# Joining the first layer's output stage and the next linear stage of a graph network, and a new split of the edge weighing

**Trace summary.** The page is one execution under the profiler, slowest core; times in us unless marked ns, Lnnn a source line. Parts: engine busy times, 40 slices in busy tenths (PEclk is TensorE's granted clock), DMA queues, the critical chain, the costliest instruction groups (busy, mean ns, idle before and its releaser), DMA issues. The chain is left out here.

```text
span 2766.3 us, 31946 instructions
## 1 busy us (share of the span) xinstructions
PE 2075.4 (75%) x7670; PEld 1435.3 (52%) x7670; DVE 1607.4 (58%) x3265; ACT 1059.0 (38%) x2743; POOL 1666.3 (60%) x1833
## 2 busy tenths in 40 slices
PE   1544444454379986759999999996769999999985
PEld 1333333343257775326666666663436666666654
DVE  9311111011046655728888888887348888888876
ACT  0122222222200001415555555554336555555553
POOL 3366666676610012348888888864648888888842
PEclk9766665667689998879999999998879999999998
DMA  3244343343378861234444444450334444444442
GB/s 89 67 106 103 106 105 99 97 104 99 80 220 258 266 194 48 77 83 111 113 113 125 111 112 114 113 110 31 88 78 113 113 114 114 113 112 112 113 90 94
DMA packets 208604, 311.77 MB, mean 113 GB/s; under 512 B 33380, under 2 KB 167526, under 8 KB 208455
## 3 DMA queue, kind: packets, MB, share of 16 engines
q0 software_dynamic: 64512, 171.82, 23.4%
q1 hardware_dynamic: 143783, 138.05, 19.1%
q10 hardware_dynamic: 160, 0.20, 0.0%
HBM read 243.75 MB, written 72.66 MB: 114 GB/s over the span
## 5 line engine op out<-in xcount | busy, mean ns | idle before, releaser
L1066 POOL DMA_INDIRECT gath<-gather_table,SRCI x880 | 847.6, 963 | 250.4 <-issue 217.7
L601 POOL DMA_INDIRECT rows_by_src<-gath,node x440 | 434.7, 988 | 229.0 <-issue 125.2
L572 PE MATMUL p_expd<-X,OHT 128*128 x880 | 309.8, 520 | 318.8 <-ACT gath L585 151.2
L1116 PE MATMUL p_sums<-gath,OH 128*128 128x272 f32 x1760 | 471.4, 407 | 57.3 <-issue 18.5
L1085 PE MATMUL p_expd<-gath,ident 128*128 128x512 f32 x880 | 433.6, 616 | 87.3 <-DVE work L1144 42.9
L572 PEld LDWEIGHTS p_expd<-X,OHT 128*128 128x128 f32 x880 | 223.7, 264 | 401.8 <-issue 358.8
L1089 PE MATMUL p_expd<-node,OHT 128*128 x1760 | 420.2, 382 | 0.0
L1116 PEld LDWEIGHTS p_sums<-gath,OH 128*128 128x128 f32 x1760 | 320.5, 192 | 181.6 <-issue 82.9
L1089 PEld LDWEIGHTS p_expd<-node,OHT 128*128 128x128 f32 x1760 | 338.7, 192 | 144.6 <-issue 109.3
L1144 DVE SCALAR_TENSOR_TENSOR work<-p_expd,VEC 128x512 f32<-128x512 f32 x440 | 282.1, 682 | 200.8 <-PE p_expd L1089 96.3
L585 ACT ACTIVATE gath<-p_expd,node 128x256 f32<-128x256 f32 x440 | 170.9, 478 | 491.5 <-remote 339.7
(11 more groups left out here) (276 smaller groups left out, 2231.2 us busy)
## 6 DMA issues: line engine op xcount, KB each, us to landing
gath<-rows_by_src SPq DMA_DIRECT2D x122, 514.0 KB
LBC<-local_rows SPq DMA_DIRECT2D x330, 128.0 KB
gath<-gather_table,SRCI POOLq DMA_INDIRECT x880
rows_by_src<-gath,node POOLq DMA_INDIRECT x440
gather_table<-gath SPq DMA_DIRECT2D x50, 132.0 KB
node<-gather_table SPq DMA_DIRECT2D x2, 3200.0 KB, 11.7
x<-X SPq DMA_DIRECT2D x5, 640.0 KB
X<-in_x SPq DMA_DIRECT2D x1, 3072.0 KB
```

Source lines behind the costliest of these rows:

```text
L572: ins = pe.matmul(expd[q % 2][:, g // 2, (g % 2) * D:(g % 2 + 1) * D], OHT[:, q % 2, g * P:(g + 1) * P], Xv[:, bass.ds(tiles[g // 2], 1), ...
L601: pool.indirect_dma_start(sup_d[:, :], bass.IndirectOffsetOnAxis(POSI[:, i:i + 1], 0), U[:, q % 4, g, :], None, bounds_check=EP - 1, oob_i ...
L1066: pool.indirect_dma_start(ROWS[:, i % (RING * G), 0:XW], None, tab_d[:, :], bass.IndirectOffsetOnAxis(SRCI[:, i:i + 1], 0)).then_inc(gathe ...
L1116: ins = pe.matmul(sums[k][:, 0:RW], OH[:, a % 2, g, :], slots(a, g, g + 1)[:, 0, :], start=(g % 2 == 0), stop=(g % 2 == 1))
```

**Timings so far.**

| what | value |
|---|---|
| median of 3 runs (lowest, highest) | 2771.21 us (2766.91, 2771.88) |
| the profiled execution: its time, its span in the trace | 2768.15 us, 2766.3 us |
| 1021.9 to 1107.2 us, first linear stage: busy PE, DVE, ACT, POOL | 56.09, 40.64, 16.43, 23.00 us |
| 1107.2 to 1182.0 us, second linear stage and the start of the loop: busy PE, DVE, ACT, POOL | 58.71, 50.69, 36.69, 28.75 us |
| 1300 to 1760 us, inside the first edge loop: busy PE, DVE, ACT, POOL | 442.90, 381.50, 267.86, 376.17 us; granted clock 1.00 |
| VectorE's weighing of two slots in that stretch (L1023) | x76, 678 ns each |
| small logit product in the stage after the first layer (L1511) | 12.7 us for 25 tiles |

**Computes.**

```python
support = segment_sum(edge_weight[:, None] * x[dst], src, N)     # first layer: rows gathered by dst, added by src
h = concatenate([x, support], axis=1)                            # N x 512
x = layernorm(x + relu(h @ W + b))                               # W is 512 x 256
emb = x
for Wl, Wr, att, b in two_layers:                                # GATv2 with 8 heads of 32
    xl, xr = emb @ Wl, emb @ Wr                                  # both N x 256
    score = einsum(leaky_relu(xl[src] + xr[dst], 0.2), att)      # per edge and head; each node also has a self edge
    ex = exp(score - segment_max(score, dst)[dst])
    tmp = segment_sum(ex / segment_sum(ex, dst)[dst] * xl[src], dst) + b
    emb = emb + gelu(tmp)
out = layernorm(x + emb)
```

**Change tried.** The first half of the first linear product, x times the upper 256 rows of W, plus the bias, is worked out in the scatter stage, one tile in every third group from group 34 on, and kept in SBUF. The weights of both linear stages are loaded there too, and `WA`, the product of Wl with the attention vector, is made there. The two linear stages become one: eight tiles of the rest of the first product (`h`) run ahead, then the second product (`o`) of a tile and the first product of the tile eight later take turns; the layer norm is made in six parts, and the logits come from TensorE (`psum_l`) in place of VectorE. In the edge loops GpSimd weighs two slots of even groups and one slot of odd ones, VectorE the rest. The diff, cut to its core:

```diff
@@ scatter stage
+            def linear_at(q):
+                t, left = divmod(q - 34, 3)
+                return t if left == 0 and 0 <= t < NT else None
 sync:
+                        if q == 8:
...
 vector:
+                        if q == 20:
+                            own_weights()
+                        t = linear_at(q - 2)
+                        if t is not None:
+                            dve.wait_ge(x_prod, t + 1)
+                            dve.tensor_tensor(FIRST_PART[:, t, :], turn[t % 2][:, 0:D], VEC[:, 0, :], ALU.add).then_inc(x_added, 1)
 tensor:
+                        t = linear_at(q)
+                        if t is not None:
...
+                            for k in range(2):
+                                ins = pe.transpose(low[:, k * P:(k + 1) * P], Xv[:, t, k * P:(k + 1) * P], ident[:, :])
+                            ins.then_inc(x_turned, 1)
+                        t = linear_at(q - 2)
+                        if t is not None:
+                            pe.wait_ge(x_flat, t + 1)
...
+                            for k in range(2):
+                                ins = pe.matmul(turn[t % 2][:, 0:D], XT0[:, k * P:(k + 1) * P], W0S[:, k * D:(k + 1) * D], start=(k == 0), stop=(k == 1))
+                            ins.then_inc(x_prod, 1)
 scalar:
+                        t = linear_at(q)
+                        if t is not None:
+                            act.wait_ge(x_turned, t + 1)
+                            if t:
+                                act.wait_ge(x_prod, t)
+                            act.activation(XT0, low[:, 0:D], ACT.Copy).then_inc(x_flat, 1)
@@ the two linear stages (the code before is in the section above)
+            BORDER = (0, 4, 8, 12, 16, 20, 25)
+            LEAD = BORDER[2]
+            DEEP = 6
+            order = [("h", t) for t in range(LEAD)]
+            for t in range(NT):
+                order += [("o", t)] + ([("h", t + LEAD)] if t + LEAD < NT else [])
+            roots = {order.index(("h", BORDER[k + 1] - 1)) + 2: k for k in range(PARTS)}
 gpsimd:
+                    for t in range(NT):
+                        pool.wait_ge(rows_copied, t + 1)
+                        if t >= DEEP:
+                            pool.wait_ge(self_ready, t - DEEP + 1)
+                        pool.tensor_tensor(ZR[:, t % DEEP, :, 0:C], heads(LR[:, t % DEEP, 0, 0:D]), heads(LR[:, t % DEEP, 1, 0:D]),
+                                           ALU.add).then_inc(z_ready, 1)
+                        pool.tensor_copy(TARGET[:, t, :], LR[:, t % DEEP, 1, 0:D]).then_inc(target_copied, 1)
...
 scalar:
+                    evacuate(*order[0])
+                    for i, (kind, t) in enumerate(order):
+                        if i in roots:
...
+                        if i + 1 < len(order):
+                            evacuate(*order[i + 1])
+                        if kind == "o":
+                            rows(t)
 tensor:
+                    transpose(*order[0])
+                    for i, (kind, t) in enumerate(order):
+                        pe.wait_ge(flat_s if kind == "h" else flat_x, t + 1)
+                        if i + 1 < len(order):
+                            transpose(*order[i + 1])
+                        if kind == "h":
+                            if t >= 2:
+                                pe.wait_ge(plus, t - 1)
+                            for k in range(2):
+                                ins = pe.matmul(psum_h[t % 2][:, 0:D], XTS[:, t % 2, k * P:(k + 1) * P], W0S[:, (k + 2) * D:(k + 3) * D],
+                                                start=(k == 0), stop=(k == 1))
+                            ins.then_inc(prod_h, 1)
+                        else:
+                            if t >= 2:
+                                pe.wait_ge(lin_copied, t - 1)
+                            for k in range(2):
+                                pe.matmul(psum_o[t % 2][:, :], XTX[:, t % 2, k * P:(k + 1) * P], WB[:, 2 * k * D:2 * (k + 1) * D],
+                                          start=(k == 0), stop=(k == 1))
+                            for k in range(2):
+                                ins = pe.matmul(psum_l[t % 2][:, 0:H], XTX[:, t % 2, k * P:(k + 1) * P], WA[:, k, :],
+                                                start=(k == 0), stop=(k == 1))
+                            ins.then_inc(prod_o, 1)
 vector:
+                    for i, (kind, t) in enumerate(order):
+                        if kind == "h":
+                            hidden(t)
+                        if i in roots:
+                            normalize(roots[i])
+                        if kind == "o" and t >= 2:
+                            tile(t - 2)
@@ edge loop of both layers
+                def by_pool_first(q):
+                    return 2 - q % 2
-                                weigh(pool, a, 0, 2, slots(a, 0, 2)[:, :, D:XW]).then_inc(by_pool, 1)
+                                weigh(pool, a, 0, by_pool_first(a), slots(a, 0, by_pool_first(a))[:, :, D:XW]).then_inc(by_pool, 1)
-                                weigh(dve, a, 2, G, ...).then_inc(by_dve, 1)
+                                weigh(dve, a, by_pool_first(a), G, ...).then_inc(by_dve, 1)
```

More of the change, by code:

```diff
@@ L168, in build @@
         T = work[:, 2 * G * D:].rearrange("p (s w) -> p s w", s=2)
+        WB = sb("WB", [P, 4 * D], FP32)
+        VEC = sb("VEC", [P, 3, D], FP32)
+        STATS = sb("STATS", [P, NT, 8], FP32)
+        MOM = sb("MOM", [P, NT, 2], FP32)
+        RSTD = sb("RSTD", [P, NT, 2], FP32)
+        x1_d = dram("x1", [NP, D], FP32)
+        X1 = gath[:, 0:NT * D].rearrange("p (t d) -> p t d", d=D)
+        WA = sb("WA", [P, 2 * H], FP32)[:, :].rearrange("p (k h) -> p k h", k=2)
+        W0S = work[:, 4 * D:8 * D]
+        FIRST_PART = gath[:, 4 * G * UW:4 * G * UW + NT * D].rearrange("p (t d) -> p t d", d=D)
         ctx, sem, ps = stage()
@@ L681, in _ @@
                     visits(pe, one)
[L684 to L710, removed]
-        XT = gath[:, 8 * D:12 * D].rearrange("p (s w) -> p s w", s=2)
[L713 to L730, removed]
@@ L732, in build @@
+        XT = gath[:, 8 * D:12 * D].rearrange("p (s w) -> p s w", s=2)
         ctx, sem, ps = stage()
         with ctx:
[L734 to L738, removed]
@@ L739, in build @@
-            O = work[:, 0:2 * D].rearrange("p (s d) -> p s d", s=2)
+            psum_s, psum_x = ps("s", [P, 512]), ps("x", [P, 512])
+            psum_h, psum_o, psum_l = [[ps(f"{n}{k}", [P, 512]) for k in range(2)] for n in "hol"]
+            BORDER = (0, 4, 8, 12, 16, 20, 25)
+            PARTS = len(BORDER) - 1
+            LEAD = BORDER[2]
[3 more added lines that the diff above has]
+                order += [("o", t)] + ([("h", t + LEAD)] if t + LEAD < NT else [])
@@ new lines, in build @@
+            O = work[:, 0:2 * D].rearrange("p (s d) -> p s d", s=2)
+            turned_s, turned_x, flat_s, flat_x, prod_h, prod_o = (
+                sem("turned_s"), sem("turned_x"), sem("flat_s"), sem("flat_x"), sem("prod_h"), sem("prod_o"))
+            chain, plus, moments, rooted, normed, stored = (
+                sem("chain"), sem("plus"), sem("moments"), sem("rooted"), sem("normed"), sem("stored"))
+            rows_copied, lin_copied, z_ready, target_copied, weighted, self_ready = (
+                sem("rows_copied"), sem("lin_copied"), sem("z_ready"), sem("target_copied"), sem("weighted"), sem("self_ready"))
@@ L740, in build, with span, heads @@
+            rows_stored = [sem(f"rows_stored{k}") for k in range(DEEP)]
+            def span(k):
+                return slice(BORDER[k], BORDER[k + 1])
+            def heads(a):
+                return a.rearrange("p (h c) -> p h c", c=C)
             with nc.Block() as block:
@@ L743, in _ @@
                 def _(sp):
[L744 to L748, removed]
@@ L749, in _ @@
-                    sp.wait_ge(stored, 16 * PIECES)
+                    done = 0
+                    for t in range(NT):
+                        if done < PARTS and t == max(0, BORDER[done + 1] - 6):
+                            sp.wait_ge(normed, done + 1)
+                            sp.dma_start(x1_d[:, :].rearrange("(t p) d -> p t d", p=P)[:, span(done)], Xv[:, span(done)]).then_inc(stored, 16)
+                            done += 1
+                        sp.wait_ge(lin_copied, t + 1)
+                        sp.dma_start(tab_d[P * t:P * t + P, :], LR[:, t % DEEP, 0, 0:XW]).then_inc(rows_stored[t % DEEP], 16)
@@ L751, in _ @@
+                    sp.wait_ge(stored, 16 * PARTS)
+                    for s in range(DEEP):
+                        sp.wait_ge(rows_stored[s], 16 * len(range(s, NT, DEEP)))
                 @block.gpsimd
                 def _(pool):
[L754 to L758, removed]
@@ L759, in _ @@
-                    lagged(pool, one, 0)
+                    CLEAR = {18: slice(0, 9), 20: slice(9, 17), 22: slice(17, NT)}
+                    for t in range(NT):
+                        pool.wait_ge(rows_copied, t + 1)
```

(67 more changed lines are left out.)

165 lines of the change are left out of this document (45 added, 120 removed).

**Effect.** Change in run time: +5.3%.

The changed kernel is slower, where the prediction said faster:

| | before | after |
|---|---|---|
| median of 10 runs each (lowest, highest) | 2770.02 us (2757.0, 2773.44) | 2913.38 us (2900.26, 2934.27) |
| ratio, 95% interval | | 1.0529 [1.0501, 1.0558] |
| profiled execution: its time, its span | 2768.15, 2766.3 us | 2921.92, 2920.1 us |
| TensorE's mean granted clock over the span | 0.882 | 0.874 |

The account below looks back on a forecast made before the run. It took GpSimd, never at rest, to bound the edge loop, with TensorE next after some 0.2 us a group. 2771 us less 30 for the linear stages and 27 for the loops gave 2714 us, range 2690 to 2743.

Parts of the forecast that it names:

- The linear stages give 30 us: Linear stages between scatter stage and first edge loop: joining them cuts 145.5 us to 115, a gain of 30 us.
- The x half in the scatter stage costs nothing: Scatter stage: the moved x half adds nothing, since GpSimd's DMA issue runs without pause and ScalarE is a group ahead.
- GpSimd never rests: Edge loops of both layers: gathers and weighings fill GpSimd's 460 us; one slot less saves at most 50 us, counted 27.
- VectorE takes about 0.34 us more in odd groups: Edge loops: VectorE, busy 381.5 of 460 us, takes about 0.34 us more in odd groups for its third slot.
- The strongest way to the other side: Edge loops and scatter: VectorE's third slot costs 37 us, the x half 50, against 30 gained: 2828 us; slower given 0.03.
- TensorE limits after another 0.2 us a group: Edge loops: TensorE is busy 442.9 of 460 us, so only some 0.2 us a group is free before it limits.

**Why the prediction was wrong.**

The forecast was 2714 us and faster; the change measured 2913.38 us, 5.3% slower. **The main cause is the new split of the weighing: GpSimd's shorter round lets it run ahead to the point where it must wait for the exponents, and the edge loop, in step before the change, stretches from 24.05 to 27.9 and 27.3 us for a chunk of four groups.** With the split alone put back the kernel took 2729.77 us; with the split kept and GpSimd's round filled up again by a multiplication that nobody needs it took 2711.43 us.

Point by point:

- *The linear stages give 30 us.* Right in direction, too small in size. From its first transposes to the first load of the loop the joined stage took 99.7 us, where I had 115. The two stages that it replaces kept TensorE busy for 106.9 of 144.7 us at a granted clock of 0.88, the joined one for 89.7 of 99.7 at 1.00. That part gained 45 us. The sums that I used, 122.3 us of TensorE before and 103 after, add the busy times of groups of matmuls that overlap in the record, and so count some time twice.
- *The x half in the scatter stage costs nothing, as GpSimd issues there without pause.* Off by up to 14 us, and the reason was misread: in the kernel before GpSimd stops 20 times in this stage for rows that ScalarE has still to make, 82.0 us in all and up to 6.2 at a time. In the profiled executions of the ten kernels that have it the scatter stage ended 0.6 to 14.1 us later than in the kernel before, 14.1 in the changed kernel itself; no run has the x half alone. Both points together, and all else but the split, measured as 28 us faster (ratio 0.990 [0.9882, 0.9918]). That this is near the forecast 30 is luck: in the changed kernel it is 45 gained and 14 lost.
- *GpSimd never rests, so what it is relieved of is gained, at most 50 us and likely 27, as far as TensorE's free time lets it.* This step failed. The first half was read rightly, and GpSimd was indeed shortened: an even and an odd group together take about 11.5 us where it isn't held up (12.03 before). In place of the gain drawn from it the trace has a loss of 185 us, 98.7 in the first layer and 86.1 in the second. Relieving GpSimd and giving the slot to nobody made the kernel 95 us slower than leaving GpSimd its work (2824.91 against 2729.77 us). What I did not look at is how much room the busy engine had ahead of what it waits for. Before it weighs a chunk's first group GpSimd issues six more groups of gathers behind that chunk: 36.0 us in the trace of before, and the exponents were there after 33.7. The room was 2.3 us. Six groups of the new round are 6 x 11.5 / 2 = 34.5 us, an estimate, which leaves 0.8 us at an unchanged 33.7. But the 33.7 did not stay. In the changed kernel GpSimd stopped for the exponents at the first weighing of every chunk, 16 times and 74.2 us in 450 us and up to 8.6 at a time, and the exponents came 40 to 48 us after the last gather. So the smaller room alone is not the loss; the way to the exponents grew with it, and why it did is open (below).
- *VectorE takes about 0.34 us more in odd groups.* It took 0.27 us (947 against 679 ns). With GpSimd's round filled up this cost nothing: 2711.43 us with the third slot on VectorE, 2729.77 without. Without the filling it came on top: 2913.38 with it, 2824.91 without.
- *The strongest way to the other side, 2828 us, from VectorE's third slot and a held-up scatter stage.* It named the wrong mechanism and was 85 us short. No run shows VectorE's work as such to be the limit: with one slot weighed by VectorE in every group, in place of two and three, the kernel took 2947.34 us, longer still.
- *TensorE limits after another 0.2 us a group.* Not what happened: it is busy for 401 of 450 us after and 433 before. Its clock, full in this stretch of the loop before, was 0.93. A mean of 0.93 is 14% of these 450 us, 63 us, at half the clock, of which a full clock could have saved at most half, 31 us; the loop lost 62 there (450 x (27.9 - 24.05) / 27.9). So the clock is at most a part. Chunk by chunk, from one chunk's exponents to the next, the same shows: the 16 chunks of the changed kernel with a granted clock of 1.00 took 25.8 to 26.9 us (one of them 28.3), the 13 with 0.83 to 0.88 took 27.9 to 31.6, and even the first kind is longer than the 24.05 of before. The clock was full in the 2711.43 us kernel, where TensorE hardly waits.

What is not settled is why the way of a chunk stays so long once GpSimd has run ahead. In the means over the first layer, 6.8 of the 10.5 us by which it grew lie before TensorE has added the targets' rows to the gathered ones (20.8 us after the last gather, 14.0 before): gathered groups lie in line for TensorE. Less work on TensorE (2818.41 us) shortened it only in part and less on VectorE (2947.34) not at all, so no single engine's load explains it. A reading that fits, but that no run singled out, is a circle: late exponents make the weighing late, TensorE has the sums of weighed groups in its fixed order ahead of the next chunk's transposes, and so the next exponents are late. Nor is it settled what brings a loop into step: one kernel, with GpSimd's round filled up in the first 40 of 110 groups only, began with the same loop as the 2711 us one and still ran out of step from its third chunk on (2853.94 us). There TensorE stood idle for 1.9 us, its granted clock was 0.51 (about half speed) in the next 6.9 us, the exponents came 4.8 us later than in the 2711 us kernel, and GpSimd, which came 2.4 us after them there, had to wait. A full round of GpSimd did not bring that loop back. So five kernels with the full round throughout kept in step and five with a shorter one fell out, but the round by itself does not decide it. A rival of the pace that no run separates from it is where in time GpSimd's weighings meet VectorE's scans: the filling moves them too (the last section shows the place).

**What to carry to other kernels.**

An engine that never rests may be what sets the pace of the others, and shortening its round is a gain only if what it waits for stays ready with room to spare: measure that room (here 2.3 us behind the exponents) before the saving is counted, and take a small one for a warning. How much is enough no run shows: 2.1 to 2.9 us held in five kernels, and in a sixth one delay of 4.8 us used it up. When a relief makes a pipelined loop slower with every engine less busy, put the relieved work back as dead work; if the time comes back, it is when the work is done and not how much of it there is. In this case the busy share that was left to the next engine did not bound the change.

**What the runs showed of the hardware.**

In the kernels whose edge loop had fallen out of step, TensorE's recorded ends were not when others could go on. Timelines of TensorE and VectorE in the changed kernel, the transpose of a chunk's scores and the scan that reads it:

```profile
1551.90 0.27 PE L1121 MATMUL p_turned<-ident,scores 128*128 128x128 f32 x1
1552.01 1.88 PE L1078 MATMUL p_expd<-gath,ident 128*128 128x512 f32 x4
...
1554.51 0.42 DVE L1153 TENSOR_TENSOR_SCAN forward<-RST,p_turned 128x128 f32<-128x128 f32 x1 [2.96 <-DMA rows_by_src<-gath,node]
```

and in the one with GpSimd's round filled up:

```profile
1542.05 0.27 PE L1124 MATMUL p_turned<-ident,scores 128*128 128x128 f32 x1
1542.36 0.42 DVE L1156 TENSOR_TENSOR_SCAN forward<-RST,p_turned 128x128 f32<-128x128 f32 x1 [1.16 <-PE p_turned L1124]
```

In the second the scan starts 0.04 us after the recorded end of the transpose, in the first 2.34 us after it, with VectorE idle; over chunks 5 to 23 of a layer the mean is 0.04 us and 1.7. The DMA named in the first is a semaphore used for something else in an earlier stage. The Trainium skill, page "Perfetto Trace Analysis", section "Tensor Engine Instruction (MATMUL, LD_WEIGHTS)", says that a matmul's end is estimated from its size, and that its semaphore update is pushed when PSUM has acknowledged the writes. That is in accord with these rows, but what held the update up for 2 us here no run shows.

A scan of VectorE also grew while GpSimd weighed. Timelines of the kernel before:

```profile
1550.27 0.48 DVE L1180 TENSOR_TENSOR_SCAN forward<-RST,carries,p_turned 128x128 f32<-128x128 f32 x1
...
1550.65 1.06 POOL L1023 TENSOR_TENSOR gath<-gath 128x512 f32<-128x512 f32 x1
...
1550.79 1.21 DVE L1181 TENSOR_TENSOR_SCAN backward<-RST,carries,forward 128x128 f32<-128x128 f32 x1
```

The scan with all of its inputs in SBUF took 1.21 us here and 1.52 in the mean of the stretch, where the like scan with one input in PSUM took 0.48, and it ended 0.3 us after the weighing. In the changed kernel the same scan, which there meets no weighing, takes 0.48 us in the mean. The Trainium skill, page "SBUF — State Buffer", section "Who interferes with whom", says that a VectorE instruction with two SBUF inputs contends with a GpSimd one that reads SBUF, for a port pair held exclusively; the trace agrees. In the kernel before it lies inside the 33.7 us, and the exponents still come 2.3 us ahead of GpSimd.

The same meeting stands where the changed kernel first falls behind. For 11.1 us after the first exponents of the first loop its TensorE and VectorE begin their work within 0.02 us of the kernel with GpSimd's round filled up. Then, in the second chunk, GpSimd's next weighing comes 0.4 us earlier and meets the chunk's first scan with all inputs in SBUF. Timelines of VectorE and GpSimd, the changed kernel:

```profile
1224.75 1.77 DVE L1154 TENSOR_TENSOR_SCAN backward<-RST,forward 128x129 f32<-128x129 f32 x1
...
1225.16 1.07 POOL L1016 TENSOR_TENSOR gath<-gath 128x512 f32<-128x512 f32 x1
```

and the one with the round filled up:

```profile
1209.43 0.43 DVE L1157 TENSOR_TENSOR_SCAN backward<-RST,forward 128x129 f32<-128x129 f32 x1
...
1210.21 1.06 POOL L1017 TENSOR_TENSOR gath<-gath 128x512 f32<-128x512 f32 x1
```

The scan took 1.77 us in place of 0.43, though it is recorded as starting first, while the weighing took its usual time, and this chunk's exponents came 3.3 us later; GpSimd made its first stop of 2.7 us. This is how it began, not what kept the loop slow: in chunks 5 to 23 only 3 of 38 such scans met a weighing, and the kernel with less work on TensorE and the one with half of the filling fell out of step without one.
